# First norm in three groups, the first weights' low parts on GpSimd, three banks for the first keys, and the context products in eight portions

## The chip, the cores and the metric

The kernel runs on one core of a Trainium2 chip. The metric is the time of one execution on the device in microseconds (us), as the median of several runs. Engines in the text: TensorE (PE; its weight loads are PEld), VectorE (DVE), ScalarE (ACT), GpSimd (POOL) and SyncE (SP), whose queue issues all DMAs here.

## What is computed

A decoder layer on x of 8 batches x 128 tokens x 512 features: attention, cross-attention to a context through a low-rank projection, and a routed feed-forward part, each behind a layer norm and added to x. Cut to what the change touches:

```python
x = x + attn(layernorm(x))         # q = h @ Wq (512 x 4096), k = h @ Wk, v = h @ Wv (512 x 1024), 32 query heads, 8 key heads
                                   # o = 0.5 * sliding-window softmax(rope(q), rope(k)) v + 0.5 * gated linear attention(softmax q, softmax k, v)
x = x + xattn(layernorm(x), ctx)   # keys and values: (Wk ctx + b) @ proj_k, (Wv ctx + b) @ proj_v, 512 tokens onto 32
x = x + ffn(layernorm(x))          # 64 experts of rank 8, the top 16 of each token
```

## The kernel before

Every engine has its own written-out list of instructions, and semaphores tie them together. A step n (0 to 63) is one group of 4 query heads (k = n // 8) for one batch of 128 tokens (b = n % 8). In front of the steps stands the start, which the change rewrites; the main loop (`for n in range(-1, N)` on each engine) runs the steps in a software pipeline: step n projects queries (`project_q`), step n - 1 is turned and scored, step n - 2 mixed with values, step n - 3 projected out.

**The start.** Each batch is loaded (`xs`), its moments taken on VectorE (BN_STATS and BN_AGGR), and for four batches at once `rsqrt` on ScalarE (Ln, then Exp) and a Newton step on VectorE (four tiny operations, each waiting for the last) give the reciprocal root; `normalise` writes h. TensorE turns h (`transpose_h`, four transposes a batch, into a bank), ScalarE copies the high part (`hi_h`, float32r) and VectorE the rest (`lo_h`). Every product with h is three matmuls: high x high, high x low, low x high.

**Weights** come in units of 128 x 512 through four raw slots, in the order of `UNITS`: two of keys and values, four of Wq, then on. ScalarE rounds a unit to its high part (`hi`), VectorE subtracts for the low part (`lo`, counted on `w_ok`). SP loads unit u when unit u - 4 has its low part.

**Keys.** `project_kv(m, pair, y)` gives keys and values of one batch into half of the bank Kp; `copy_kv` moves two batches (`kall`, `v`) to memory before the next pair may write. Then for four batches (quad m): softmax of keys (`softmax_k`, `exp_k`, `sum_k`, `normalise_k`), the gate (`gate_abs`, `gate_exp`, `gate_ln`, `gate_k`, `gate_hi`, `gate_lo`), the rotation on GpSimd (`rotate_k_cos`, `_sin`, `_add`: kr, kswap, kr), two turns (`transpose_kr`, `transpose_ks`) and four `decays`, each two matmuls and an exponential on ScalarE (`exp_dec`), all in Kp one after another. `context` multiplies the context by the projections, 8 batches x 4 chunks into the bank Wp, in step 0, and then the column sums of the projections into PO.

## Time and profile before

| | us |
|---|---|
| median of 3 runs | 889.28 |
| the runs | 889.0, 891.36, 889.28 |
| the profiled execution | 884.26 |
| its span | 882.5 |
| TensorE matmuls busy | 834.2 (95%) |
| VectorE busy | 653.7 (74%) |
| GpSimd busy | 558.1 (63%) |
| ScalarE busy | 525.0 (59%) |

The span runs from the first to the last instruction of the profiled execution; 1.8 us of the profiled execution's time lie outside it. Busy times are of the whole span: the start, the steps and the end of the program have different limits. A row of a timeline gives the start, the time (of a merged group from its first start to its last end), engine, line, operation, out<-in, sizes and count, and in brackets the idle time of the engine before it and who ended it. Times of TensorE are modelled at their ends; its starts are the safer numbers.

### The profile page before, as it was taken

Reading aid. Unit: us, or ns where it says so; the run is one execution under the profiler, and the core shown is the slowest. Engines: PE = TensorE matmul, PEld = TensorE weight load, DVE = VectorE, ACT = ScalarE, POOL = GpSimd, SP = SyncE. Lnnn points to the kernel's source line nnn. Section 1 sums busy time; section 2 is a strip of 40 time slices with the busy share of each in tenths; the row PEclk is TensorE's granted clock in tenths of the full one; section 3 lists DMA queues with packets and bytes.
Section 4 is the critical chain, followed back from the end, with each engine's and each line's share of the span. In section 5 each row is a group of like instructions: output and inputs, shape, how many; then the busy total and the mean of one; then the engine's idle time right before and its main releaser. Section 6 shows DMA issues by size and latency. Waiting matters only on the chain. (4 is left out here: it accounts for less than half of the span.)

```text
span 882.5 us, 15397 instructions
## 1 busy us (share of the span) xinstructions
PE 834.2 (95%) x4956; PEld 684.5 (78%) x4956; DVE 653.7 (74%) x1276; ACT 525.0 (59%) x1386; POOL 558.1 (63%) x557
## 2 busy tenths in 40 slices
PE   4699999999999999999999999999999997899887
PEld 3688888888888888888888888888887864456555
DVE  7646878677777877787778686868787889877743
ACT  2655566566665656565656475756565545765763
POOL 0456766767676767685767685858586734755451
PEclk9999999999999999999999999999999999999999
DMA  7511011111100110011011101010101000000000
GB/s 246 150 35 48 13 50 37 31 29 38 37 25 25 36 38 25 25 36 37 25 27 47 37 13 48 25 37 13 49 1 49 1 1 1 1 13 13 13 25 36
DMA packets 26783, 31.68 MB, mean 36 GB/s; under 512 B 2624, under 2 KB 15168, under 8 KB 26704
## 3 DMA queue, kind: packets, MB, share of 16 engines
q1 hardware_dynamic: 26704, 30.70, 11.6%
q8 instruction: 41, 0.67, 0.3%
q14 instruction: 38, 0.31, 0.1%
HBM read 28.59 MB, written 2.10 MB: 35 GB/s over the span
## 5 line engine op out<-in xcount | busy, mean ns | idle before, releaser
L1764 POOL TENSOR_TENSOR qr<-qs,cst 128x512 f32<-128x512 f32 x64 | 83.1, 1299 | 148.5 <-ACT qs L1040 148.5
L1040 ACT ACTIVATE qs<-bank 128x512 f32<-128x512 f32 x64 | 38.3, 598 | 120.7 <-PE bank L570 120.7
L568 PE MATMUL bank<-wq_hi,hT_hi 128*128 128x512 f32 x256 | 109.5, 428 | 0.0
L1048 ACT ACTIVATE eq<-qs,qmx 128x128 f32<-128x128 f32 x256 | 99.7, 399 | 14.1 <-DVE qmx L1418 14.1
L635 PE MATMUL bank<-wo_hi,oF 128*128 128x512 f32 x256 | 104.6, 408 | 0.0
L570 PE MATMUL bank<-wq_hi,hT_lo 128*128 128x512 f32 x256 | 101.1, 395 | 0.0
L636 PE MATMUL bank<-wo_lo,oF 128*128 128x512 f32 x256 | 100.7, 393 | 0.0
L569 PE MATMUL bank<-wq_lo,hT_hi 128*128 128x512 f32 x256 | 100.1, 391 | 0.0
L1418 DVE TENSOR_REDUCE qmx<-qs 128x4 f32<-128x512 f32 x64 | 43.8, 685 | 74.9 <-ACT qs L1040 74.9
L529 PE MATMUL bank<-wkv_hi,hT_hi 128*128 128x256 f32 x256 | 87.2, 341 | 8.2 <-ACT v L989 3.5
L1757 POOL TENSOR_TENSOR qswap<-qs,cst 128x256 f32<-128x256 f32 x128 | 91.7, 739 | 0.0
L1770 POOL TENSOR_TENSOR qr<-qr,qswap 128x512 f32<-128x512 f32 x64 | 81.6, 1274 | 9.2
L1778 POOL TENSOR_TENSOR pw<-pw,srz 128x384 f32<-128x384 f32 x64 | 53.2, 832 | 49.4 <-DVE srz L1454 49.4
L1066 ACT ACTIVATE ob<-bank 128x512 bf16<-128x512 f32 x64 | 38.2, 597 | 68.4 <-PE bank L625 68.4
L531 PE MATMUL bank<-wkv_hi,hT_lo 128*128 128x256 f32 x256 | 73.3, 286 | 0.0
L610 PEld LDWEIGHTS bank<-qdT,dec 128*128 128x128 f32 x512 | 65.2, 191 | 10.4 <-issue 10.0
L530 PE MATMUL bank<-wkv_lo,hT_hi 128*128 128x256 f32 x256 | 73.2, 286 | 0.0
L1876 POOL TENSOR_TENSOR ex<-ex,xrz 128x512 f32<-128x512 f32 x32 | 34.4, 1075 | 58.2 <-DVE xrz L1608 58.1
L598 PEld LDWEIGHTS bank<-krT,qrT 128*128 128x128 f32 x512 | 65.6, 191 | 3.4 <-ACT qrT L1055 0.6
L625 PE MATMUL bank<-pT,v 128*128 128x512 f32 x128 | 67.4, 609 | 0.3 <-DVE pT L1468 0.3
L610 PE MATMUL bank<-qdT,dec 128*128 128x128 f32 x512 | 67.5, 275 | 0.0
L1774 POOL TENSOR_TENSOR eq<-eq,qrz 128x512 f32<-128x512 f32 x64 | 66.8, 1043 | 0.0
(212 smaller groups left out, 2330.9 us busy)
## 6 DMA issues: line engine op xcount, KB each, us to landing
raw<-in_Wq SPq DMA_DIRECT2D x32, 256.0 KB, 2.8
raw<-in_Wo SPq DMA_DIRECT2D x32, 256.0 KB, 2.7
xs<-in_x SPq DMA_DIRECT2D x8, 256.0 KB, 4.6
raw<-in_Wk SPq DMA_DIRECT2D x16, 128.0 KB, 2.3
raw<-in_Wv SPq DMA_DIRECT2D x16, 128.0 KB, 2.8
ctx_sb<-in_ctxT SPq DMA_DIRECT2D x4, 512.0 KB, 7.1
out_x<-fin SPq DMA_DIRECT2D x8, 256.0 KB, 2.0
raw<-in_AT SPq DMA_DIRECT2D x4, 256.0 KB, 2.6
```

The lines of the kernel that those rows point to most:

```text
L529: pe.matmul(to, hi[c], wkv_hi[:, c, :], start=(c == 0), stop=False)
L531: mm = pe.matmul(to, lo[c], wkv_hi[:, c, :], start=False, stop=(c == C - 1))
L568: pe.matmul(Qp[:, :], hi[c], wq_hi[k % 2][:, c, :], start=(c == 0), stop=False)
L569: pe.matmul(Qp[:, :], hi[c], wq_lo[k % 2][:, c, :], start=False, stop=False)
L570: mm = pe.matmul(Qp[:, :], lo[c], wq_hi[k % 2][:, c, :], start=False, stop=(c == C - 1))
L610: mm = pe.matmul(Lp[:, i * P:(i + 1) * P], dec[:, b, P + LO[i]:P + LO[i] + P], qdT[:, i, :], start=True, stop=True)
L635: pe.matmul(Wp[:, :], oF[:, g, :], wo_hi[k % 2][:, g, :], start=(g == 0), stop=False)
L636: mm = pe.matmul(Wp[:, :], oF[:, g, :], wo_lo[k % 2][:, g, :], start=False, stop=(g == GRP - 1))
L1048: op = act.activation(eq[:, g, :], qs[:, g, :], ACT.Exp, bias=qmx[:, g:g + 1], accum_out=qsm[:, g:g + 1])
L1757: op = pool.tensor_tensor(to[:, :, half], src[:, :, other], sin, ALU.mult)
L1764: pool.tensor_tensor(qr[:, :, :], qs[:, :, :], table(K_COS, GRP), ALU.mult).then_inc(qrope_a, 1)
L1770: pool.tensor_tensor(qr[:, :, :], qr[:, :, :], qswap[:, :, :], ALU.add).then_inc(qrope_ok, 1)
```

## The change

- **Norm.** Groups of 2, 2 and 4 batches instead of 4 and 4. On VectorE moments of later batches stand between the groups, and lo_h of a batch stands among them; TensorE turns two batches, projects keys of the first, turns two more.
- **Weights.** The low parts of the first six units (two of keys and values, the four Wq slices of head group 0) go to GpSimd (`lo_early`, counted on a new semaphore `w_early`); `split(u)` picks the semaphore. ScalarE does the high parts earlier.
- **Banks.** The first three pairs of keys use Kp, PO and PO, Lp in turn: `kv_bank(0, 0)` is Kp, (0, 1) PO, (1, 0) PO, (1, 1) Lp. Only (1, 0) waits for an earlier copy. `transpose_kr(0)` waits for the first copy alone; the context sums and the first `linear_scores` wait for the copies out of PO and Lp.
- **Queries.** project_q(0) stands on TensorE ahead of the turns of batches 4 to 7; the loops of all engines begin at n = 1, and steps -1 and 0 are written out ahead of them.
- **Context.** Three batches' products, then one at a time between the turns and decays.
- **SP.** The keys' weights are issued behind x[1] instead of behind x[3] (both versions issue them ahead of x[4]); proj and two context pieces come ahead of Wq slices 2 and 3 and of the sums' constants.
- ScalarE and VectorE do `exp_k(1)`, `gate_ln(1)`, `sum_k(1)` in the start; GpSimd does the rotation of the second quad behind that of the first queries.

```diff
+
+EARLY = 6
+GROUPS = [(0, 2), (2, 4), (4, 8)]
+CONTEXT_PARTS = 6
 
 
...
+    def split(u):
+
+        return (w_early, u + 1) if u < EARLY else (w_ok, u + 1 - EARLY)
+
+    def kv_bank(m, pair):
+        return Kp if m >= 2 else ((Kp, PO), (PO, Lp))[m][pair]
...
+        def load_context(c):
+            sp.dma_start(ctx_sb[:, c, :, :], ctxT[:, c * P:(c + 1) * P, :].rearrange("b p d -> p b d")).then_inc(ctx_in, 16)
 
         for b in range(B):
             sp.dma_start(xs[:, b, :], x[b]).then_inc(x_in[b], 16)
             if b == 1:
                 sp.dma_start(ident, consts[:, K_ID:K_ID + P]).then_inc(ident_in, 16)
-            if b == HALF - 1:
                 load(0)
                 load(1)
-        load(2)
-        load(3)
+            if b == HALF - 1:
+                load(2)
+                load(3)
         sp.dma_start(cst[:, K_COS:K_AB], consts[:, K_COS:K_AB]).then_inc(consts_in, 16)
-        sp.dma_start(dec[:, B - 1, :], consts[:, K_AB:K_ALL]).then_inc(sums_in, 16)
+        sp.dma_start(proj_sb[:, :, :], proj.rearrange("(c p) k -> p c k", p=P)).then_inc(ctx_in, 16)
+        load_context(0)
+        load_context(1)
         load(4)
         load(5)
-        sp.dma_start(proj_sb[:, :, :], proj.rearrange("(c p) k -> p c k", p=P)).then_inc(ctx_in, 16)
-        for c in range(NT):
-            sp.dma_start(ctx_sb[:, c, :, :], ctxT[:, c * P:(c + 1) * P, :].rearrange("b p d -> p b d")).then_inc(ctx_in, 16)
+        sp.dma_start(dec[:, B - 1, :], consts[:, K_AB:K_ALL]).then_inc(sums_in, 16)
+        load_context(2)
+        load_context(3)
...
         pe.wait_ge(ident_in, 16)
-        for b in range(HALF):
-            transpose_h(b)
-        pe.wait_ge(hT_lo_ok, HALF)
-        for pair in range(2):
-            for y in range(2):
-                project_kv(0, pair, y)
+        transpose_h(0)
+        transpose_h(1)
+        project_kv(0, 0, 0)
+        transpose_h(2)
+        transpose_h(3)
+        project_kv(0, 0, 1)
+        project_kv(0, 1, 0)
+        project_kv(0, 1, 1)
+        project_q(0, 0)
+        project_q(0, 1)
         for b in range(HALF, B):
             transpose_h(b)
-        pe.wait_ge(hT_lo_ok, B)
         for pair in range(2):
             for y in range(2):
                 project_kv(1, pair, y)
-
-        for n in range(-1, N):
+        transpose_kr(0)
+        context(0, 3)
+        transpose_ks(0)
+        context(3, 4)
+        decays(0, 0)
+        context(4, 5)
+        decays(0, 1)
+        context(5, 6)
+        decays(0, 2)
+        context(6, 7)
+        decays(0, 3)
+        context(7, 8)
+        context_sums()
+
+        for n in range(1, N):
...
         rsqrt(0)
-        for b in range(HALF):
-            hi_h(b)
         hi(0)
         hi(1)
+        hi_h(0)
+        hi_h(1)
         rsqrt(1)
+        hi(2)
+        hi(3)
+        hi_h(2)
+        hi_h(3)
+        hi(4)
         copy_kv(0, 0)
+        hi(5)
+        rsqrt(2)
         copy_kv(0, 1)
+        gate_abs(0)
+        gate_exp(0)
+        exp_k(0)
+        gate_ln(0)
+        copy_q(0)
         for b in range(HALF, B):
             hi_h(b)
-        gate_abs(0)
-        gate_exp(0)
-        hi(2)
-        exp_k(0)
-        gate_ln(0)
-        hi(3)
-        gate_hi(0)
-        copy_kv(1, 0)
-        hi(4)
-        hi(5)
         act.wait_ge(sums_in, 16)
         act.activation(ab[:, :], dec[:, B - 1, :], ACT.Copy).then_inc(ab_ok, 1)
+        gate_hi(0)
+        exp_q(0)
+        copy_kv(1, 0)
         copy_kv(1, 1)
+        copy_krT(0)
         hi(6)
+        gate_abs(1)
+        gate_exp(1)
+        copy_ksT(0)
         hi(7)
+        exp_dec(0, 0)
         hi(8)
-
-        for n in range(-1, N):
+        exp_dec(0, 1)
+        exp_k(1)
+        gate_ln(1)
+        exp_dec(0, 2)
+        for u in units_at(0):
+            hi(u)
+        exp_dec(0, 3)
+        act.wait_ge(cp_ps, CONTEXT_PARTS)
+        act.activation(cp[:, :, :, :], Wp[:, :].rearrange("p (b a k) -> p a b k", b=B, a=2), ACT.Copy).then_inc(cp_ok, 1)
+
+        for n in range(1, N):
...
+        dve.memset(ones[:, :], 1.0).then_inc(ones_ok, 1)
+        moment(0)
+        moment(1)
+        variance1(0)
         normalise(0)
-        for b in range(HALF):
-            lo_h(b)
-        lo(0)
-        lo(1)
-        variances(1)
+        moment(2)
+        lo_h(0)
+        moment(3)
+        variance1(1)
+        lo_h(1)
         normalise(1)
-        for b in range(HALF, B):
-            lo_h(b)
-        dve.memset(ones[:, :], 1.0).then_inc(ones_ok, 1)
+        moment(4)
+        lo_h(2)
+        moment(5)
+        lo_h(3)
+        moment(6)
+        moment(7)
+        variance1(2)
+        normalise(2)
         softmax_k(0)
-        lo(2)
+        lo_h(4)
+        lo_h(5)
         sum_k(0)
         gate_k(0)
-        lo(3)
-        lo(4)
-        lo(5)
+        lo_h(6)
+        lo_h(7)
+        max_q(0)
+        recip_q(0)
+        softmax_k(1)
         lo(6)
         lo(7)
         lo(8)
-
-        for n in range(-1, N):
+        sum_k(1)
+        for u in units_at(0):
+            lo(u)
+        decay_k(0)
+        context_bias()
+
+        for n in range(1, N):
...
+        def lo_early(u):
+            kind, k, c, _ = UNITS[u]
+            pool.wait_ge(hi_ok, u + 1)
+            source = raw[:, u % SLOTS, :]
+            if kind == "kv":
+                op = pool.tensor_tensor(wkv_lo[:, 2 * c:2 * c + 2, :], source.rearrange("p (c d) -> p c d", c=2),
+                                        wkv_hi[:, 2 * c:2 * c + 2, :].bitcast(F32), ALU.subtract)
+            else:
+                op = pool.tensor_tensor(wq_lo[k % 2][:, c, :], source, wq_hi[k % 2][:, c, :].bitcast(F32), ALU.subtract)
+            op.then_inc(w_early, 1)
+
+        pool.wait_ge(h_ok, 2)
+        lo_early(0)
+        lo_early(1)
+        pool.wait_ge(h_ok, 4)
+        for u in range(2, EARLY):
+            lo_early(u)
         pool.wait_ge(consts_in, 16)
         rotate_k_cos(0)
         rotate_k_sin(0)
         rotate_k_add(0)
         normalise_k(0)
         gate_lo(0)
-
-        for n in range(-1, N):
+        rotate_q(0)
+        normalise_q(0)
+        rotate_k_cos(1)
+        rotate_k_sin(1)
+        rotate_k_add(1)
+
+        for n in range(1, N):
```

How the instructions stand now, at two places. On ScalarE, from the copy of the first pair of keys to the gate. Before (from the second rsqrt):

```order
L946 ACTIVATE lnv<-veps 128x4
L948 ACTIVATE rstd<-lnv 128x4
L985 ACTIVATE kall<-bank 128x256
L989 ACTIVATE v<-bank 128x256
L985 ACTIVATE kall<-bank 128x256
L989 ACTIVATE v<-bank 128x256
L952 ACTIVATE hT_hi<-bank 128x4x128 x4
L995 ACTIVATE gate<-kall 128x512
L999 ACTIVATE gate<-gate 128x512
L975 ACTIVATE wq_hi_51<-raw 128x512
L1007 ACTIVATE ek<-ek 128x512
L1003 ACTIVATE gate<-gate 128x512
```

Now (the first row is the second half of the copy of the first pair; ahead of that copy stands the high part of Wq slice 2, and the wq_hi below is slice 3):

```order
L1033 ACTIVATE v<-bank 128x256
L1019 ACTIVATE wq_hi_51<-raw 128x512
L990 ACTIVATE lnv<-veps 128x4
L992 ACTIVATE rstd<-lnv 128x4
L1029 ACTIVATE kall<-bank 128x256
L1033 ACTIVATE v<-bank 128x256
L1039 ACTIVATE gate<-kall 128x512
L1043 ACTIVATE gate<-gate 128x512
L1051 ACTIVATE ek<-ek 128x512
L1047 ACTIVATE gate<-gate 128x512
L1084 ACTIVATE qs<-bank 128x512
L996 ACTIVATE hT_hi<-bank 128x4x128 x4
```

The high parts of Wq slices 2 and 3 now stand ahead of the first copy of keys and ahead of the last rsqrt, and the copy of the first queries (qs) ahead of hT_hi of batches 4 to 7; before, hT_hi of these batches stood behind the copies of keys and ahead of the gate.

On VectorE, from the last Newton steps to the low parts of h. Before:

```order
L1351 TENSOR_TENSOR newt<-rstd 128x4
L1353 TENSOR_TENSOR newt<-newt,veps 128x4
L1355 TENSOR_SCALAR newt<-newt 128x4
L1357 TENSOR_TENSOR rstd<-rstd,newt 128x4
L1362 TENSOR_SCALAR h<-xs,mv,rstd 128x512 x4
L1368 TENSOR_TENSOR hT_lo<-bank,hT_hi 128x4x128 x4
L1545 MEMSET ones 128x128
L1386 TENSOR_REDUCE kmx<-kall 128x4
L1390 TENSOR_TENSOR ek<-kall,kmx 128x512
L1381 TENSOR_TENSOR wq_lo_52<-raw,wq_hi_51 128x512
```

Now:

```order
L1412 TENSOR_TENSOR newt<-rstd 128x4
L1414 TENSOR_TENSOR newt<-newt,veps 128x4
L1416 TENSOR_SCALAR newt<-newt 128x4
L1418 TENSOR_TENSOR rstd<-rstd,newt 128x4
L1423 TENSOR_SCALAR h<-xs,mv,rstd 128x512 x4
L1447 TENSOR_REDUCE kmx<-kall 128x4
L1451 TENSOR_TENSOR ek<-kall,kmx 128x512
L1429 TENSOR_TENSOR hT_lo<-bank,hT_hi 128x4x128 x2
L1455 TENSOR_REDUCE ksm<-ek 128x4
L1459 RECIPROCAL krz<-ksm 128x4
```

The softmax of the first keys (kmx, ek) has moved from behind the four hT_lo to ahead of them, the sum and the gate stand between the first two and the last two, and the wq_lo is gone, to GpSimd, where six such subtractions (wkv_lo, wq_lo) now stand ahead of the rotation of the keys.

## Rows read from the trace of the kernel before

**Rows 1.** Busy time by stretch: five engines; two of PE alone.
```profile
20.00:30.00 10.00, 7.24 (x53) 6.71 (x52) 5.47 (x14) 4.94 (x13) 3.40 (x4) 1.00 0.85 230
...
200.00:400.00 200.00, 200.00 (x1239) 171.53 (x1238) 152.10 (x273) 123.98 (x337) 142.22 (x142) 1.00 0.11 33
...
20.00:27.00 7.00, 6.25 (x46) 5.96 (x45) 2.57 (x8) 1.97 (x8) 0.54 (x1) 1.00 1.13 301
...
16.50:21.90 5.40, 5.37 (x24) 1.00 0.84 248
22.70:25.70 3.00, 2.96 (x24) 1.00 1.20 293
```

**Rows 2.** Timeline of TensorE: start us, us, line, out<-in, count, idle before.
```profile
10.19 3.65 PE L515 MATMUL bank<-cst,h 128*128 128x128 f32 x16 [10.19 <-DVE h L1362]
...
25.73 1.91 PE L515 MATMUL bank<-cst,h 128*128 128x128 f32 x16
29.64 0.39 PE L529 MATMUL bank<-wkv_hi,hT_hi 128*128 128x256 f32 x1 [2.01 <-DVE hT_lo L1368]
...
34.53 0.39 PE L529 MATMUL bank<-wkv_hi,hT_hi 128*128 128x256 f32 x1 [1.75 <-ACT v L989]
...
47.35 7.25 PE L643 MATMUL bank<-proj_sb,ctx_sb 128*128 128x64 f32 x64
54.44 1.06 PE L648 MATMUL bank<-proj_sb,ones 128*128 128x64 f32 x8
...
55.79 0.39 PE L568 MATMUL bank<-wq_hi,hT_hi 128*128 128x512 f32 x1
56.02 0.39 PE L569 MATMUL bank<-wq_lo,hT_hi 128*128 128x512 f32 x1
```

**Rows 3.** DMA issues by line, three stretches: KB each, median us to landing.
```profile
cst<-in_consts SPq DMA_DIRECT2D x1, 576.0 KB, 6.5
...
raw<-in_Wq SPq DMA_DIRECT2D x2, 256.0 KB, 3.0
...
ctx_sb<-in_ctxT SPq DMA_DIRECT2D x1, 512.0 KB, 7.3
```

**Rows 4.** Timeline of the SP queue: when those were issued.
```profile
8.26 0.46 SPq L484 DMA_DIRECT2D cst<-in_consts  x1
...
15.81 0.93 SPq L471 DMA_DIRECT2D raw<-in_Wq  x2
...
17.26 5.37 SPq L490 DMA_DIRECT2D ctx_sb<-in_ctxT  x4
```

**Rows 5.** Timeline of VectorE, 8 to 35 us.
```profile
8.70 0.16 DVE L1351 TENSOR_TENSOR newt<-rstd 128x4 f32<-128x4 f32 x1 [0.51 <-ACT rstd L948]
...
9.49 1.92 DVE L1362 TENSOR_SCALAR h<-xs,mv,rstd 128x512 f32<-128x512 f32 x4
...
27.11 2.48 DVE L1368 TENSOR_TENSOR hT_lo<-bank,hT_hi 128x512 fp32r<-128x512 f32 x4 [4.09 <-ACT hT_hi L952]
...
31.02 0.68 DVE L1381 TENSOR_TENSOR wq_lo<-raw,wq_hi 128x512 fp32r<-128x512 f32 x1
...
33.19 1.53 DVE L1381 TENSOR_TENSOR wq_lo<-raw,wq_hi 128x512 fp32r<-128x512 f32 x1
```

**Rows 6.** Timeline of GpSimd, 26 to 36 us.
```profile
26.46 1.28 POOL L1784 TENSOR_TENSOR kr<-kall,cst 128x512 f32<-128x512 f32 x1 [26.02 <-ACT kall L985]
27.70 1.41 POOL L1757 TENSOR_TENSOR kswap<-kall,cst 128x256 f32<-128x256 f32 x2
...
32.77 1.40 POOL L1804 TENSOR_TENSOR ek<-ek,krz 128x512 f32<-128x512 f32 x1 [2.22 <-DVE krz L1398]
```

**Rows 7.** The same two engines near 744 us.
```profile
744.41 0.91 DVE L1495 TENSOR_SCALAR nt<-nt 128x4 f32<-128x4 f32 x1
...
744.24 1.06 POOL L1876 TENSOR_TENSOR ex<-ex,xrz 128x512 f32<-128x512 f32 x1 [0.38 <-DVE xrz L1608]
```

**Rows 8.** Timeline of ScalarE near 31 us.
```profile
31.13 0.63 ACT L1007 ACTIVATE ek<-ek 128x512 f32<-128x512 f32 x1 [0.90 <-DVE ek L1390]
```

More of the change, by code:

```diff
@@ L445, in banded, with fetch @@
         return pw[:, 0:NB * (P + BLK)].rearrange("p (i s) -> p i s", i=NB)[:, :, 0:to]
+    def split(u):
+        return (w_early, u + 1) if u < EARLY else (w_ok, u + 1 - EARLY)
+    def kv_bank(m, pair):
+        return Kp if m >= 2 else ((Kp, PO), (PO, Lp))[m][pair]
+    def fetch(engine, u):
+        kind, k, c, _ = UNITS[u]
+        to = raw[:, u % SLOTS, :]
+        if kind == "kv":
+            to = to.rearrange("p (c d) -> p c d", c=2)
+            for a, of in enumerate((Wk, Wv)):
+                rows = of[2 * c * P:(2 * c + 2) * P, k * D:(k + 1) * D]
+                engine.dma_start(to[:, :, a * D:(a + 1) * D], rows.rearrange("(c p) n -> p c n", p=P)).then_inc(raw_in[u % SLOTS], 16)
+        elif kind == "o":
+            engine.dma_start(to, Wo[(GRP * k + c) * P:(GRP * k + c + 1) * P, :]).then_inc(raw_in[u % SLOTS], 16)
+        elif k < KVH:
+            engine.dma_start(to, Wq[c * P:(c + 1) * P, k * GRP * D:(k + 1) * GRP * D]).then_inc(raw_in[u % SLOTS], 16)
+        else:
+            engine.dma_start(to, (AT, BT)[k - KVH][c * P:(c + 1) * P, :]).then_inc(raw_in[u % SLOTS], 16)
     def steps(n, lag):
@@ L458, in load @@
         def load(u):
[L459 removed]
             if u >= SLOTS:
[L461 to L473 removed]
+                sp.wait_ge(*split(u - SLOTS))
+            fetch(sp, u)
+        def load_context(c):
+            sp.dma_start(ctx_sb[:, c, :, :], ctxT[:, c * P:(c + 1) * P, :].rearrange("b p d -> p b d")).then_inc(ctx_in, 16)
         for b in range(B):
@@ L522, in project_kv @@
                     pe.wait_ge(dec_ok, HALF * (m - 1))
-                if pair == 1 or m == 1:
+                if pair == 1 and m >= 2:
                     pe.wait_ge(v_ok, 2 * m + pair)
-                pe.wait_ge(w_ok, NUMBER["kv", k, 1] + 1)
+                if pair == 0 and m == 1:
+                    pe.wait_ge(v_ok, 2)
+                pe.wait_ge(*split(NUMBER["kv", k, 1]))
             hi, lo = of_token(b)
-            to = Kp[:, y * 2 * D:(y + 1) * 2 * D]
+            to = kv_bank(m, pair)[:, y * 2 * D:(y + 1) * 2 * D]
             for c in range(C):
@@ L536, in transpose_kr @@
             pe.wait_ge(krope_ok, m + 1)
-            pe.wait_ge(v_ok, min(2 * (m + 1) + 2, 2 * NQ))
+            pe.wait_ge(v_ok, min(2 * (m + 1) + 2, 2 * NQ) if m else 1)
             for y in range(HALF):
@@ L566, in project_q @@
                 if b == 0:
-                    pe.wait_ge(w_ok, NUMBER["q", k, c] + 1)
+                    pe.wait_ge(*split(NUMBER["q", k, c]))
                 pe.matmul(Qp[:, :], hi[c], wq_hi[k % 2][:, c, :], start=(c == 0), stop=False)
@@ L608, in linear_scores @@
                 pe.wait_ge(lin_ok, n)
+            else:
+                pe.wait_ge(v_ok, 4)
             for i in range(NB):
@@ L633, in project_o @@
                 if b == 0:
-                    pe.wait_ge(w_ok, NUMBER["o", k, g] + 1)
+                    pe.wait_ge(*split(NUMBER["o", k, g]))
                 pe.matmul(Wp[:, :], oF[:, g, :], wo_hi[k % 2][:, g, :], start=(g == 0), stop=False)
@@ L637, in project_o, with context @@
             mm.then_inc(w_ps, 1)
-        def context():
+        def context(first, last):
             pe.wait_ge(ctx_in, 16 * (NT + 1))
-            for b in range(B):
+            for b in range(first, last):
                 for c in range(NT):
@@ L735, in _ @@
                 scores(n - 1)
-            if n == 0:
-                context()
             if steps(n, 2):
@@ L816, in begin_down @@
             else:
-                pe.wait_ge(w_ok, NUMBER["q", KVH, C - 1] + 1)
+                pe.wait_ge(*split(NUMBER["q", KVH, C - 1]))
                 pe.wait_ge(x1_ok, N)
@@ L943, in rsqrt @@
         def rsqrt(g):
-            of = slice(g * HALF, (g + 1) * HALF)
+            of = slice(*GROUPS[g])
             act.wait_ge(var_ok, g + 1)
@@ L1358, in normalise @@
             dve.wait_ge(newton_ok, 4 * g + 4)
-            for b in range(g * HALF, (g + 1) * HALF):
-                if g:
+            for b in range(*GROUPS[g]):
+                if b >= HALF:
                     dve.wait_ge(hT_ps, b - HALF + 1)
```

50 lines of the change are left out of this document (19 added, 31 removed).

## The prediction

> **What bounds the kernel now.** I read the busy time by stretch first. Between 200 and 400 us TensorE is busy for all 200.00 us, while VectorE has 152, GpSimd 142 and ScalarE 124 [rows 1]. There only TensorE's own work counts, so whatever is won or lost before it is carried to the end unless another engine runs out of its slack. The change adds no matmul, removes none and touches nothing behind the first two tokens of head group 0. So the whole question is one number: when does TensorE start the first matmul of step n = 1? Before, that is at 55.79 us [rows 2]. Ahead of it TensorE is often idle: 7.24 us busy of the ten from 20 to 30 [rows 1].
>
> Then the timeline of TensorE [rows 2]. It waits until 10.19 for the first normalised batch, 2.01 us at 29.64 for hT_lo, 1.75 at 34.53 for the bank Kp. It is slow at first too: 24 matmuls of 128x256 took 5.4 us from 16.5, and 24 of the same took 3.0 from 22.7 [rows 1]. 256 columns in 0.22 us are 1.2 GHz, the later pace (0.12) belongs to the 2.4 GHz level, though the granted-clock column prints 1.00 in both stretches [rows 1]. The change goes at each of these waits.
>
> **Pure work as a floor.** From 29.64, where keys of the second half begin, TensorE needed 26.2 us to reach 55.79 [rows 2]. Of that 2.8 us are the two halves of project_q(0) (12 matmuls, 0.23 us apart), now moved ahead, and some 6.7 us are gaps. The rest, which the new order also has behind that point: 5.8 us of keys and values (48 x 0.12), 7.1 of context, 0.9 of context sums, 0.45 for each of two turns (a quarter of the sixteen transposes in 1.91), two matmuls like project_q's, 0.4, for each of four decays [rows 2]: with restarts about 16.6 us. If every handoff in the new order is covered by context pieces of 0.9 us, step 1 starts 16.6 us after the first key matmul of the second half. I expect it: each decay needs one exponential of ScalarE, 0.6 us [rows 8], with one or two other 0.6 us operations beside it, per context piece. So what remains is when that matmul starts; it was 29.64.
>
> **The chain to it, in the new order.**
> 1. Landing of the Q weights. The queue's order up to cst holds the same bytes as before, and cst was issued at 8.26 and landed 6.5 us later, at 14.8 [rows 3, 4]. Before, Q slices 2 and 3 were issued at 15.81 on an empty queue and were there after 3.0 us, at 18.8 [rows 3, 4]. Now proj and two context pieces stand ahead: 0.13 + 1.05 MB, and 0.52 MB of the slices themselves. At the 301 GB/s of 20 to 27 us [rows 1] that is 5.7 us: slice 2 at 19.6, slice 3 at 20.5. Bounds: 18.8 if the queue is faster, 22.5 at the 230 GB/s of the whole stretch [rows 1].
> 2. ScalarE has the high part of slice 2 in front of copy_kv(0, 0), the one of slice 3 in front of the third rsqrt. At some 0.6 us for a high part and for each half of a copy at most [rows 8] slice 3 is done at 21.3 and the reciprocal root at 21.7. All before this has slack: the first transposes move up from 10.19 to about 7.3 (two batches' moments instead of four), keys of tokens 0 to 3 run from 10.3 to 21.4, part of it at 1.2 GHz, and none of it is late for step 3.
> 3. GpSimd splits slices 2 and 3 at 1.28 us each (as its kr, of the same size [rows 6]): 20.3 to 22.8. project_q(0) ends at 24.2.
> 4. Now VectorE's normalise(2) meets GpSimd. A wq_lo on VectorE took 0.68 us alone, and 1.53 when it began at 33.19 beside GpSimd's ek of 32.77 to 34.17: it ended 0.55 us behind ek's end [rows 5, 6]. So the two take turns, one whole instruction each. Operations that read a bank don't: four hT_lo in 2.48 us ran beside GpSimd's kswap [rows 5, 6]. A tiny 128x4 scale-and-add waited too: 0.91 us, until 744.24 + 1.06 had passed [rows 7]. normalise(2) has four tiny dependent operations (0.16 us alone) and four in 1.92 us [rows 5]. Behind the last split GpSimd goes straight on with the rotation of kall: 1.28, 1.41 for two, 1.28, or 3.9 us [rows 6]. Each tiny operation needs the one before it, so GpSimd slips one instruction in between every two: the fourth is done when the rotation is, at about 26.4, not 22.6. Batch 4 is normalised at 27.0, batch 7 at 28.4. Cost of the turns: 3.8 us.
>    On this sharing the Trainium skill (GPSIMD Engine Reference, 8. Key points) says that GpSimd contends with VectorE instructions that have two SBUF inputs or use a two-port mode; it gives no duration. By it three of the four tiny operations wait (two inputs), the third, with one input, only in such a mode; if not, one turn falls away and the time would be some 0.7 us lower, 882.0. The row at 744.41, an operation of just that kind, waited [rows 7], so I keep four.
> 5. VectorE kmx and ek, 0.68 each as the wq_lo alone [rows 5]: 29.7. ScalarE exp, ln, copy_q, and only then the high part of batch 4, at 0.5 to 0.6 each [rows 8]: 31.85. VectorE hT_lo 0.69: 32.55. The keys of the second half start at 32.6, three us **later** than before (29.64).
>
> **Sum.** 32.6 + 16.6 = 49.2 us for the start of step 1, against 55.79: 6.6 us earlier. The second half's matmuls start later, but project_q(0) is behind them, each pair has a bank of its own, and context fills the gaps of turns and decays. The other engines reach step 1 no worse than before: ScalarE has exp_k(1) and gate_ln(1) done, VectorE ends decay_k(0) about 1.3 us behind TensorE's start. Edits at nothing: the ones memset (0.17 us, while VectorE waits for x), the split of w_ok in two semaphores, decode of more instructions (TensorE has some six rows more). The profiled execution took 884.26 us, so it would become 877.7; the median of the runs is 5.0 higher, at 889.28, and I predict **882.7 us**.
>
> **The rivals.**
> - *The clock falls back.* TensorE has nothing between 24.2 and 27.0, then only sixteen transposes, then nothing from 29.2 to 32.6. Before, its longest gap since it was fast was 2.01 us, around transposes, and the pace held [rows 2]; gaps of 2.8 and 3.4 are not in the trace. If it falls, the keys of the second half run at 0.21 instead of 0.12 us, as from 16.5 to 21.9 [rows 1]: over a like 5.3 us it does 24 matmuls instead of 44, 2.3 us lost. Result 885.0; if it stays low up to 40 us, 3.8 us lost, 886.5. The Trainium skill (TensorE: Matmul & The Clock Gate, What's actually happening) calls the low clock the default, which activity releases; by it a fall is likelier than this trace bears out. I give it 0.26.
> - *No turns.* The tiny operations pass through and normalise(2) ends by 24.2. For it: one row only shows a tiny one waiting [rows 7]. Against it: the 1.53. Then the second half starts at 28.4, step 1 at 45.0, 10.8 us won: 878.5. Chance 0.12.
> - *Much of it is off.* Late weights (22.5) and the low clock together leave 1.2 us: 888.1, no change. Chance 0.10.
> - *Slower: the context stands in front of the Q weights.* ScalarE takes slices 2 and 3 in order before copy_kv, so every engine stands until they land. One context piece took 7.3 us from issue to landing [rows 3]. If pieces followed one another instead of overlapping, slice 3 would land at 14.8 + 2 x 7.3 + 3.0 = 32.4, 11.9 later than I have it: 5.3 us slower, 894.6. It turns into a loss once slice 3 lands behind 27.1. Against it: four pieces issued within 5.4 us from 17.26 [rows 4], at 301 GB/s together [rows 1]. Chance 0.04.
> - That the change doesn't do what it says is excluded by its code: the order is written out.
>
> **The numbers.** My forecast has 0.48: its own range is 880.5 to 884.5, by the bounds of step 1. About 0.3%, 2.7 us, is what a measurement can tell from no change. Faster by more (below 886.6): 0.48 + 0.12 + 0.24 of the clock's 0.26 = 0.84. The same: 0.02 + 0.09 = 0.11. Slower: 0.04 and 0.01 for the unknown = 0.05. The range takes in the rivals on both sides but the last two: 878.4 to 887.2.
>
> **What would show it.** First transposes near 7.3 us; wq_hi of slice 3 near 20.7; newt and rstd of the third group stretched to over a us each, between GpSimd's kr and kswap; a TensorE gap of some 3 us before the transposes of batches 4 to 7, and another one, put down to hT_lo, before the keys at 32.6; the pace of the matmuls behind it tells on the clock; from there no gap over 0.5 us; step 1 at 49.2. If slice 3 lands before 19 or the newt rows are 0.16 us, I am wrong on the slow side; if the keys' matmuls at 33 are 0.21 apart, the clock rival holds. A lead at step 1 that is not there at the end would break the claim that nothing else binds.

## The result, and the profile after

The changed kernel takes 882.05 us as the median of four runs (881.43 to 883.36), against 889.14 for the kernel before on the same chip (888.99 to 891.36): ratio 0.9927, 95% interval 0.9911 to 0.9943. The prediction was 882.7. The profiled execution took 883.36 us, its span 881.6.

The stretches that answer to [rows 1], of the profile after (five engines, then granted clock, DMA share, GB/s):

```profile
20.00:30.00 10.00, 5.14 (x25) 3.55 (x24) 7.88 (x10) 3.58 (x10) 6.38 (x6) 0.92 0.90 248
30.00:35.00 5.00, 2.29 (x11) 1.98 (x10) 2.78 (x7) 4.06 (x9) 0.55 (x1) 0.50 0.00 0
35.00:40.00 5.00, 5.00 (x30) 5.00 (x30) 1.92 (x4) 2.93 (x11) 4.86 (x6) 0.63 0.00 0
40.00:60.00 20.00, 20.00 (x153) 18.82 (x151) 10.08 (x21) 12.33 (x29) 9.25 (x10) 1.00 0.20 67
```

TensorE's timeline, beside [rows 2]:

```profile
21.91 0.50 PE L593 MATMUL bank<-wq_hi,hT_hi 128*128 128x512 f32 x1 [1.24 <-POOL wq_lo L1901]
...
27.46 2.85 PE L536 MATMUL bank<-cst,h 128*128 128x128 f32 x16 [3.33 <-DVE h L1423]
33.02 0.58 PE L554 MATMUL bank<-wkv_hi,hT_hi 128*128 128x256 f32 x1 [2.71 <-DVE hT_lo L1429]
...
52.03 0.48 PE L593 MATMUL bank<-wq_hi,hT_hi 128*128 128x512 f32 x1
```

Step 1 starts at 52.03 us, against 55.79 [rows 2]. The two large gaps are 3.33 and 2.71 us; behind 33.02 there is none (20.00 busy of the 20 us from 40). But the granted clock is 0.50 from 28.5 us, in the transposes behind the first of the two gaps, to 38.7.

The Newton step on VectorE, beside [rows 5], then what GpSimd did meanwhile:

```profile
21.94 1.19 DVE L1412 TENSOR_TENSOR newt<-rstd 128x4 f32<-128x4 f32 x1 [3.20 <-ACT rstd L992]
23.17 1.21 DVE L1414 TENSOR_TENSOR newt<-newt,veps 128x4 f32<-128x4 f32 x1
24.41 0.65 DVE L1416 TENSOR_SCALAR newt<-newt 128x4 f32<-128x4 f32 x1
25.10 0.64 DVE L1418 TENSOR_TENSOR rstd<-rstd,newt 128x4 f32<-128x4 f32 x1
25.77 3.00 DVE L1423 TENSOR_SCALAR h<-xs,mv,rstd 128x512 f32<-128x512 f32 x4
```

```profile
20.60 2.51 POOL L1901 TENSOR_TENSOR wq_lo<-raw,wq_hi 128x512 fp32r<-128x512 f32 x2 [4.84 <-ACT wq_hi L1019]
23.08 1.28 POOL L1859 TENSOR_TENSOR kr<-kall,cst 128x512 f32<-128x512 f32 x1
24.32 1.39 POOL L1832 TENSOR_TENSOR kswap<-kall,cst 128x256 f32<-128x256 f32 x2
25.86 1.26 POOL L1869 TENSOR_TENSOR kr<-kr,kswap 128x512 f32<-128x512 f32 x1
```

Each of the four tiny operations, 0.16 us alone [rows 5], ends just behind the end of one GpSimd operation: the second split at 23.11, kr at 24.36, the two kswap near 25.02 and 25.71. The first h of the four took 1.63 us by its line's durations (the others 0.54), up to 27.40, behind the end of the last kr (27.12). ScalarE starts the high parts of Q slices 2 and 3 at 19.89 and 20.95.

**Behind the start the change alters nothing.** The first step's addition to x comes 28.1 us behind the start of step 1 in both kernels (83.9 and 80.2 us). From there to the same addition of each later step the two traces agree within 0.25 us up to the sixty-first; then the changed kernel loses 1.3 to 1.4 us near 710 us, where its granted clock was 0.83 against 1.00. Behind the last addition (737.6 and 735.2) the profiled execution of before needs 144.9 us, this one 146.4. The clock falls once in both there, at some 750 and 752 us. The second addition of the cross-attention already comes 24.8 us behind the last one of the attention in the first and 26.2 in the second, and the difference stays; why a like fall cost nothing in the first is not shown. Neither loss belongs to the change: the second profile of before, below, needs 146.4 us for the same end, and before with extra matmuls loses the 1.4 us near 710.

### The profile page after: what moved, and what is told of

Its sections match the earlier page's. It is cut to its first block and busy times, and to the rows that moved or that the text cites. A ratio compares the mean times of both kernels' runs of the same rounds, so it can differ in the third digit from the quotient of the medians.

```text
span 881.6 us, 15407 instructions
## 1 busy us (share of the span) xinstructions
PE 837.1 (95%) x4956; PEld 687.3 (78%) x4956; DVE 650.9 (74%) x1275; ACT 525.3 (60%) x1388; POOL 562.9 (64%) x563
```

## Experiments

All times are compared with runs of the kernel before on the same chip. "Step 1" is the start of its first matmul in the profiled execution. The expectations stand as they were written before each run. The changed kernel's 882.05 us belongs to a set with before at 889.14, the runs below to sets with before at 888.06 to 888.73. So a difference of a us from the changed kernel is not told by the medians; where it matters, compare the ratios and their intervals (0.9911 to 0.9943 for the changed kernel).

### The kernel before once more

> The kernel before, unchanged, for a second profile. Its profiled execution took 884.26 us, its other runs 889.0 to 891.4. If TensorE's clock, in the start or at the turn to the last part, makes that difference, this profile shows it: either about 884 with a clock of 0.998 as the first, or about 889 with the granted clock under 1.00 in some stretch of 10 us. If the 5 us are noise of another kind, a profile near 889 has the same rows as the first one.

889.02 us (883.84 to 890.03, ten runs), ratio 0.9991 (0.9967 to 1.0016). Its profiled execution took 888.61 us, a span of 886.8, and shows what the first profile did not. TensorE's stretches (busy, granted clock, DMA) and timeline:

```profile
30.00:35.00 5.00, 3.27 (x23) 0.88 0.28 62
35.00:40.00 5.00, 3.70 (x22) 0.78 0.50 151
40.00:45.00 5.00, 3.31 (x10) 0.56 0.56 147
45.00:50.00 5.00, 3.88 (x13) 0.76 0.03 11
```

```profile
33.44 0.39 PE L529 MATMUL bank<-wkv_hi,hT_hi 128*128 128x256 f32 x1 [1.74 <-ACT v L989]
...
58.82 0.39 PE L568 MATMUL bank<-wq_hi,hT_hi 128*128 128x512 f32 x1
```

Behind the gap of 1.74 us at 33.44 the clock falls (low from 33.8 to 37.2 us), then again at 40.6, in the wait for the turned keys, and stays low up to 47.4. Step 1 starts at 58.82, not 55.79. The falls cost more than the 3.0 us between these: the keys of the second half had started at 28.57 here and at 29.64 in the first profile, since the clock rose earlier in the first keys. From there to step 1 it is 30.25 against 26.15 us, 4.1 more. The same code, then, has a start of 55.8 or of 58.8 us. In the largest group of runs of before, beside the second set of experiments, the three at a mean clock of 0.998 took 883.87 to 884.18 us, the 18 at 0.985 to 0.992 took 886.8 to 893.6.

### The kernel before, without idle time

```diff
+        def warm(count):
+            for i in range(count):
+                pe.matmul(Wp[:, 0:2 * D], hT_hi[:, 0, 0:P], wkv_hi[:, 0, :], start=True, stop=True)
...
+        warm(12)
         pe.wait_ge(hT_lo_ok, B)
...
+            if pair == 0:
+                warm(11)
+        pe.wait_ge(w_ok, 3)
+        warm_q(3)
```

`warm_q` is the same with 512 columns of wq_hi; 4 and 2 more of it stand around transpose_ks(0) and 3 ahead of decays(0, 2).

> The kernel before, with 23 extra matmuls of 256 columns and 12 of 512 in the gaps of its start (their result goes to a bank that nothing reads yet): behind the turns of batches 4 to 7, between the two pairs of keys, and around the turns of kr and ks. Theory: the runs of before at 887 to 893 us lose about 3 us in the start because the clock falls behind the gap near 33.4 us (step 1 at 58.82 there, 55.79 in the profile at 884.26). With no gap left it stays high: granted clock 1.00 from 25 to 50 us, step 1 at 55.8 to 56.3, and a time of 885.0 to 886.5 (3 us under 888.7). Rival 1: the few fast runs of before owe their time to something else; then step 1 comes at 56 to 58 and the time stays at 888 to 889. Rival 2: the extra matmuls are in the way (each row of them delays a real one by up to 0.23 us, some 1 us in all): 887.

886.87 us (884.59 to 890.41, ten runs), ratio 0.9993 (0.9973 to 1.0013): no difference that the runs show. In its profile (884.59 us) the granted clock is 1.00 from 20 to 60 us:

```profile
54.72 0.39 PE L568 MATMUL bank<-wq_hi,hT_hi 128*128 128x512 f32 x1
```

Step 1 at 54.72 is 4.1 us earlier than in the trace above, and all of that is won from the keys of the second half on: they start at 28.51 in this one and at 28.57 in that one, the clock having risen at nearly the same place in the first keys. Against the first profile of before it is 1.1 us earlier, which is that rise alone. So the trace bears the theory out for the start, but the runs show at most some 2 us of it (the interval's lower end, 0.9973). The profile lost 1.4 us near 710, which b0_again had not. What the unprofiled runs lost, and whether in the start, no trace shows: this stays open.

### The changed kernel, without idle time

```diff
         project_q(0, 1)
+        warm(12)
         for b in range(HALF, B):
             transpose_h(b)
+        warm(10)
```

Here `warm` has 512 columns.

> Adds 12 matmuls of 128x512 between project_q(0) and the turns of batches 4 to 7, and 10 between these and the keys of the second half, into a bank that is not in use and is overwritten later; they fill TensorE's two gaps of about 3 us and add nothing to the chain. Theory of the clock (it falls in these gaps): the keys of the second half run at 0.12 us a matmul from 33.0, step 1 starts near 49.6 instead of 52.03, 2.4 us won, and the granted clock is 1.00 from 20 to 50. Rival (the clock fell for another reason, or the lost pace was hidden by VectorE's hT_lo): granted clock still 0.57 from 30 to 40, or step 1 unchanged. Time 879.6 or 882.

879.67 us (878.99 to 880.87), ratio 0.9894 (0.9879 to 0.9909). The same stretches of TensorE:

```profile
20.00:30.00 10.00, 7.93 (x41) 1.00 0.84 233
30.00:40.00 10.00, 8.75 (x68) 1.00 0.00 0
```

```profile
49.45 0.48 PE L593 MATMUL bank<-wq_hi,hT_hi 128*128 128x512 f32 x1
```

The keys start at 32.91, as in the changed kernel (33.02), but run 0.12 us apart instead of 0.21, and step 1 starts at 49.45, 2.6 us earlier. The 22 matmuls compute nothing. So the 2.4 us of medians (882.05 to 879.67, intervals apart) are the clock.

### GpSimd waits for the norm

```diff
         for u in range(2, EARLY):
             lo_early(u)
+        pool.wait_ge(h_ok, B)
         pool.wait_ge(consts_in, 16)
         rotate_k_cos(0)
```

> GpSimd begins the rotation of the first keys only when all eight batches are normalised. Theory of the turns: the four tiny Newton operations of the third group take 0.16 us each but for the first (until the last split ends, near 23.1), batch 7 is normalised near 25.8 instead of 28.8, the keys of the second half start near 30.1 instead of 33.0, step 1 starts 2.9 us earlier than 52.03, near 49.1. If the gaps on TensorE are then short enough for the clock to hold, another 2.4 us: 46.7. Rival (no turns, the small operations are slow for another reason): the Newton rows stay over 0.6 us and nothing moves but GpSimd. Time: 3 us under the changed kernel, 879.

879.22 us (879.02 to 880.29), ratio 0.9891 (0.9875 to 0.9908). VectorE:

```profile
22.92 1.18 DVE L1412 TENSOR_TENSOR newt<-rstd 128x4 f32<-128x4 f32 x1 [4.18 <-ACT rstd L992]
24.13 0.16 DVE L1414 TENSOR_TENSOR newt<-newt,veps 128x4 f32<-128x4 f32 x1
24.33 0.17 DVE L1416 TENSOR_SCALAR newt<-newt 128x4 f32<-128x4 f32 x1
24.53 0.16 DVE L1418 TENSOR_TENSOR rstd<-rstd,newt 128x4 f32<-128x4 f32 x1
24.73 1.92 DVE L1423 TENSOR_SCALAR h<-xs,mv,rstd 128x512 f32<-128x512 f32 x4
```

With GpSimd quiet, three of the four take 0.16 us again and four batches are normalised in 1.92 instead of 3.00 us. Only the first still waits, for the last split. The stretch from rstd to the last h shrinks from 6.8 to 3.7 us. In this run the Q weights came a us later (rstd at 22.7 instead of 21.7), and the rotation, now behind h, made ek take a turn in its place (1.27 instead of 0.69 us): keys at 31.47, 1.55 earlier, and step 1 at 49.24, 2.8 earlier, since the clock, which fell here too (at 24.1 and at 30.9 us), was back at 34.3 us instead of 38.7. A wait *added* on GpSimd makes the kernel 2.8 us faster; some 1.2 of them, by step 1 against the keys' start, came through the clock.

### The split back on VectorE

```diff
         variance1(2)
+        lo(4)
+        lo(5)
         normalise(2)
...
-        for u in range(2, EARLY):
-            lo_early(u)
```

Units 0 to 3 are split on VectorE too, among the moments.

> The changed kernel with the low parts of the first six units back on VectorE (0.68 us each instead of 1.28 on GpSimd), those of Q slices 2 and 3 ahead of normalise(2). Theory (turns): GpSimd has nothing before the keys are there, so its rotation starts at 22.2 instead of 23.1; VectorE is free for the Newton step at 22.6; the four tiny operations then take turns with kr, kswap, kswap, kr and the fourth is done when the rotation is, at 26.1 instead of 25.7: nothing won, nothing lost, 881.5 to 882.6. Rival 1: GpSimd and VectorE don't meet in whole instructions, the Newton step is done at 23.3 and the rest is 2.5 us earlier: 879.5. Rival 2: VectorE becomes the bound, its 4 us of subtractions stand ahead of moments and hT_lo: a gap in the keys of the first half, normalise(2) past 27, 883.5 to 885.

882.33 us (881.1 to 882.72), ratio 0.9922 (0.9907 to 0.9937), the changed kernel's time. VectorE, and GpSimd beside it:

```profile
23.44 0.16 DVE L1412 TENSOR_TENSOR newt<-rstd 128x4 f32<-128x4 f32 x1
23.64 1.23 DVE L1414 TENSOR_TENSOR newt<-newt,veps 128x4 f32<-128x4 f32 x1
24.90 0.66 DVE L1416 TENSOR_SCALAR newt<-newt 128x4 f32<-128x4 f32 x1
```

```profile
23.56 1.29 POOL L1865 TENSOR_TENSOR kr<-kall,cst 128x512 f32<-128x512 f32 x1 [23.11 <-ACT kall L1029]
```

The first operation slipped in 0.1 us ahead of kr and took 0.16; from the second on each waits. So the turns come with the rotation as with the split. The runs don't tell this kernel from the changed one: moving the six subtractions to GpSimd is worth nothing that they show. The trace has parts on both sides. From rstd to the last h it is 6.1 us instead of 6.9, since no split stands ahead of the first tiny operation. But the Q weights came later (the high part of slice 2 at 21.11 instead of 19.89, in a trace whose queue was also later), so the keys start at 33.51, 0.5 later. Step 1 is at 51.30 even so, 0.7 earlier, because the clock was back at 36.4 us instead of 38.7.

### The Q weights ahead of the context

```diff
+        load(4)
+        load(5)
         sp.dma_start(proj_sb[:, :, :], proj.rearrange("(c p) k -> p c k", p=P)).then_inc(ctx_in, 16)
         load_context(0)
         load_context(1)
-        load(4)
-        load(5)
```

> SP issues Wq slices 2 and 3 ahead of proj and the context. Theory of the chain (the slices' landing sets the third rsqrt, ScalarE waits 4.3 us for it in order): slice 2 lands near 16.5, slice 3 near 17.5 instead of 19.9 and 20.9; normalise(2) starts near 19.3 and is nearly done before GpSimd's rotation begins; the keys of the second half start near 27 instead of 33.0 and step 1 near 46 (44 if the clock holds). Time 6 us under the changed kernel, 876. Rival (another wait takes its place, for instance the context now lands too late for the products): keys at 27, but a gap ahead of the first context product, and less than 3 us won.

879.68 us (877.96 to 880.99), ratio 0.9891 (0.9875 to 0.9907). Slice 2's high part starts at 15.50 and slice 3's at 17.12 us, instead of 19.89 and 20.95: 4 us earlier. The next wait takes most of it. VectorE:

```profile
20.05 1.30 DVE L1416 TENSOR_SCALAR newt<-newt 128x4 f32<-128x4 f32 x1
21.39 0.65 DVE L1418 TENSOR_TENSOR rstd<-rstd,newt 128x4 f32<-128x4 f32 x1
22.08 3.23 DVE L1423 TENSOR_SCALAR h<-xs,mv,rstd 128x512 f32<-128x512 f32 x4
...
28.82 1.29 DVE L1429 TENSOR_TENSOR hT_lo<-bank,hT_hi 128x512 fp32r<-128x512 f32 x2 [2.19 <-ACT hT_hi L996]
```

The moments of batches 6 and 7 end at 18.5 and are now the last to come, and kr met the third operation (1.30 us). The keys start at 29.57, 3.5 us earlier, with a gap of 3.54 us ahead of them. The clock fell in it (0.50 from 30 to 35 us), and step 1 is at 48.75, 3.3 us earlier than the changed kernel. The keys near 27 and the 876 us that I expected did not come. The rival's size did, under 3 us won, but not by its cause: there is no gap ahead of the context.

### The context in one piece

The changed kernel deals the context out in six portions (three batches, then five times one), not in eight as the title has it.

```diff
         transpose_kr(0)
-        context(0, 3)
         transpose_ks(0)
-        context(3, 4)
         decays(0, 0)
...
         decays(0, 2)
-        context(6, 7)
+        context(0, 8)
         decays(0, 3)
-        context(7, 8)
```

> The changed kernel with the context products in one piece of 64 matmuls between the third and fourth decay, as before, instead of in six portions. Theory of the prediction (context pieces cover the handoffs of turns and decays): the handoffs come open, 1.4 us between kr and ks, 0.7 before the first decay, 1.1 to 1.5 each before the second and third: 4 to 5.5 us, step 1 at 56 to 57.5 and the time 886 to 887.5, most of the gain gone. Rival: the gaps are covered otherwise, or TensorE has slack there because VectorE or GpSimd sets step 1: under 1 us lost, 882 to 883.

896.73 us (893.47 to 897.58), ratio 1.0102 (1.007 to 1.0133): neither theory. TensorE:

```profile
48.56 0.74 PE L582 MATMUL bank<-ab,g_hi 128*128 128x448 f32 x1 [0.63 <-ACT dec L1072]
...
49.47 13.75 PE L670 MATMUL bank<-proj_sb,ctx_sb 128*128 128x64 f32 x64
...
65.43 0.77 PE L593 MATMUL bank<-wq_hi,hT_hi 128*128 128x512 f32 x1
```

The handoffs came open as expected: 0.89, 1.51, 0.63 and 0.63 us, 3.7 together. But the clock fell in them, and the 64 matmuls of the context took 13.75 us instead of 7.25 [rows 2]. Their stretch has no gap, yet the clock came back only near 70 us, in step 1. Step 1 started at 65.43, 13.4 us late.

The same with the extra matmuls of the warmed kernel:

```diff
         transpose_kr(0)
+        warm(4)
         transpose_ks(0)
+        warm(6)
         decays(0, 0)
+        warm(3)
         decays(0, 1)
+        warm(3)
```

> The context in one piece as in e6_context_block, with the extra matmuls of e3_warm in the two gaps ahead of the keys and 4, 6, 3 and 3 more between kr and ks, ahead of the decays and between them, so that TensorE's gaps don't count as idle. Theory: of the 14.6 us that e6_context_block lost, the handoffs are 3.7 (0.89 + 1.51 + 0.63 + 0.63 in its trace) and the rest is the clock, which stayed at the low level from 45 us to past 70, the 64 context matmuls alone 13.75 instead of 7.25 us. With the clock held: context in 7.3 us, step 1 at 53 to 53.5 and 883 to 883.8. Rival: context products in one piece are slow by themselves behind the decays (13 us again): 889 to 890.

886.0 us (884.41 to 886.35), ratio 0.9968 (0.9946 to 0.999). TensorE:

```profile
33.72 0.39 PE L554 MATMUL bank<-wkv_hi,hT_hi 128*128 128x256 f32 x1 [0.63 <-DVE hT_lo L1434]
46.31 7.25 PE L670 MATMUL bank<-proj_sb,ctx_sb 128*128 128x64 f32 x64
```

With the gaps filled the same block takes 7.25 us. (One fall is left, from 23.8 to 27 us, behind a wait of 2.47 us for the Q weights, where no filler stands.) Step 1 is at 54.67, over a us later than I expected, 0.8 of it because the Q weights landed late again. From the first key matmul to step 1 it is 20.95 us, against 16.5 in the warmed kernel with portions. So dealing the context out covers 4.4 us of handoffs. The other 10.7 us of medians (896.73 to 886.0) are the clock, but not all of them are the portions' merit: the two gaps ahead of the keys are filled here too, and that alone was worth 2.4 us in the warmed kernel. By the traces the portions save 12.9 us from the first key matmul to step 1 (31.9 in one piece, 19.0 in the changed kernel): 4.4 of handoffs and some 8.5 of clock.

### One bank for the first keys

```diff
-        return Kp if m >= 2 else ((Kp, PO), (PO, Lp))[m][pair]
+        return Kp
```

In the changed kernel the four pairs of the two halves use Kp, PO, PO and Lp. The waits for the copies out of Kp are those of before.

> The changed kernel with all keys in the one bank Kp, as before, and the waits for the copies that go with it. Theory: the second pair of each half waits for the copy of the first. In the first half that is 0.75 us as before, but it lies ahead of the Q weights' arrival and costs nothing; in the second it is 1.75 us between the pairs and 0.8 us before transpose_kr, of which the context can cover nothing: 2.5 us, the time 884.5, and 885.5 if the clock, low in that stretch anyway, stays low longer for the gap. Rival: the kr row from GpSimd is what transpose_kr and the rest wait for, so the waits for the bank are hidden: under 0.5 us, 882 to 882.5.

883.29 us (880.85 to 885.7, ten runs), ratio 0.9944 (0.992 to 0.9969), 1.2 us above the changed kernel by the medians, but the two intervals overlap. TensorE:

```profile
21.56 0.55 PE L552 MATMUL bank<-wkv_hi,hT_hi 128*128 128x256 f32 x1 [4.19 <-issue]
...
32.36 0.38 PE L552 MATMUL bank<-wkv_hi,hT_hi 128*128 128x256 f32 x1 [0.78 <-DVE hT_lo L1427]
...
38.40 0.36 PE L552 MATMUL bank<-wkv_hi,hT_hi 128*128 128x256 f32 x1 [2.91 <-issue]
...
53.05 0.48 PE L591 MATMUL bank<-wq_hi,hT_hi 128*128 128x512 f32 x1
```

The waits are larger than I had them: 4.19 us in the first half, since ScalarE's copy stands behind the Q weights' arrival, 2.91 in the second, where it stands behind exp_q, and 0.84 ahead of kr. Yet only 1.0 us reaches step 1. TensorE then does the second pair of keys and the queries up to 29.7 us, where it stood idle before, and its last gap is 0.78 us. The clock is low from 20.2 to 27 us, ahead of the transposes, and 1.00 from there on, through the gap of 2.91 us too. So the keys start at 32.36 at the full pace: the bank's wait moves idle time.

### The first norm in groups of four

```diff
-GROUPS = [(0, 2), (2, 4), (4, 8)]
+GROUPS = [(0, 4), (4, 8)]
```

Four moments stand ahead of the first variance1.

> The changed kernel with the first norm in two groups of four batches, as before. First transposes at 10.2 instead of 7.4. Theory of the prediction (all of it has slack ahead of Q slices 2 and 3, whose landing sets the rest): keys of the first half end near 20.5 to 21.5 instead of 19.1, the queries' first half at 22, the second, for GpSimd's split, at 24.3 at the latest: 0 to 0.5 us lost, 882.0 to 882.6. Rival: the 2.8 us come through, because the keys of the first half, half of them at the low clock, end later than the splits: step 1 at 54 to 54.8, 884.5.

884.22 us (880.49 to 885.72), ratio 0.9939 (0.9916 to 0.9963), 2.2 us above the changed kernel by the medians, but the two intervals overlap. TensorE:

```profile
13.29 1.94 PE L536 MATMUL bank<-cst,h 128*128 128x128 f32 x8 [13.29 <-DVE h L1422]
...
36.38 0.58 PE L554 MATMUL bank<-wkv_hi,hT_hi 128*128 128x256 f32 x1 [3.54 <-DVE hT_lo L1428]
```

The first transposes come at 13.29, not 10.2: VectorE waited 4.04 us for x[2], which now lands behind the keys' weights. So the groups of two and the new order of loads belong together. The keys of the first half end at 26.1 us, 7 us later than in the changed kernel (19.1), and step 1 is at 54.31, as the rival has it. The keys of the second half start 3.4 us later than in the changed kernel, step 1 only 2.3 later: the clock was low here for some 3.4 us, from 36.2, instead of 10.

### All of it together

The Q weights first, GpSimd's wait, and on ScalarE:

```diff
         gate_exp(0)
+        hi_h(4)
+        hi_h(5)
         exp_k(0)
+        hi_h(6)
+        hi_h(7)
         gate_ln(0)
         copy_q(0)
-        for b in range(HALF, B):
-            hi_h(b)
```

> The changed kernel with GpSimd's rotation of the keys waiting for all of h (no turns with the Newton step), the Q weights ahead of the context in SP's queue, and on ScalarE hT_hi of batches 4 and 5 ahead of exp_k, of 6 and 7 ahead of the gate's ln. Theory: the start is one chain, Q weights, split on GpSimd, Newton step, softmax of keys, copies, hT_hi, hT_lo, and each edit takes its own piece out of it. Slice 3's high part at 17.1, newton done at 20.2, batch 7 normalised at 22.2, turns to 24.0, first hT_lo at 24.5, keys of the second half at 25.5, step 1 at 42.5 to 45: 873.5 to 876. Rival 1: the rotation, now behind h, comes late to its turn (kr at 22.2 to 26.1, softmax of keys behind it): a gap between the keys and transpose_kr or the decays gives half of it back; step 1 at 46.5, 877.5. Rival 2: below step 1 at 48.5 another engine binds (VectorE or GpSimd still busy with the start): the residual of the first step comes at 76.5, and the time is that of the earlier versions, 879.5.

872.58 us (870.72 to 874.17), ratio 0.9835 (0.9795 to 0.9875). TensorE:

```profile
24.85 0.38 PE L554 MATMUL bank<-wkv_hi,hT_hi 128*128 128x256 f32 x1 [1.60 <-DVE hT_lo L1431]
...
41.77 0.48 PE L593 MATMUL bank<-wq_hi,hT_hi 128*128 128x512 f32 x1
```

The last gap is 1.60 us, the granted clock 1.00 from 10 to 40 us, and step 1 is at 41.77, 10.3 us earlier than in the changed kernel. The first addition to x comes at 69.9, again 28.1 us behind: no other engine binds yet.

Then, with all four hi_h ahead of exp_k(0), in softmax_k on VectorE:

```diff
             dve.tensor_reduce(kmx[:, :], kall[:, :, :], AX.X, ALU.max).then_inc(kmax_ok, 1)
+            for b in between:
+                lo_h(b)
...
-        softmax_k(0)
-        lo_h(4)
-        lo_h(5)
+        softmax_k(0, (4, 5))
+        lo_h(6)
         sum_k(0)
         gate_k(0)
-        lo_h(6)
```

> Built on e5_all: hT_hi of batches 4 to 7 all ahead of exp_k on ScalarE, and hT_lo of batches 4 and 5 between the maximum and the subtraction of the softmax of keys on VectorE. In e5_all TensorE's last gap was 1.60 us, for hT_lo, which stood behind ek, and ek took 1.27 instead of 0.68 us beside GpSimd's kswap. Theory: hT_lo of batch 4 at 22.9 to 23.6, keys of the second half at 23.6 instead of 24.85, nothing behind it late (GpSimd normalises ek at 26.9 either way): step 1 at 40.6, 871.3 us, 1.2 less than e5_all. Rival: exp_k one us later makes the sum of keys, the gate and hT_lo of batches 6 and 7 late; then a gap opens inside the keys or ahead of the decays and step 1 stays at 41.8, 872.5.

871.98 us (871.22 to 872.53, five runs), ratio 0.9806 (0.9792 to 0.982). TensorE:

```profile
21.70 2.03 PE L536 MATMUL bank<-cst,h 128*128 128x128 f32 x16
24.27 0.39 PE L554 MATMUL bank<-wkv_hi,hT_hi 128*128 128x256 f32 x1 [0.54 <-DVE hT_lo L1429]
```

The keys start 0.6 us earlier and step 1 at 41.17, half of what I expected, because the transposes started 0.4 us later in this run. The version beats both kernels: 10 us under the changed one.

## Why the prediction was right, point by point

**Right, by their rows.** The first transposes (7.3 forecast, 7.38), the high part of slice 3 (done at 21.3 forecast, 21.6), project_q(0) at 24.1 (24.2), the turns (batch 4 normalised at 27.0 forecast, 27.40; the last at 28.4 and 28.77), hT_lo ahead of the keys (its operands at 31.85 forecast, its start at 32.28), the keys' start (32.6 forecast, 33.02), no gap behind it. The 16.6 us of pure work stand too: the warmed kernel needed 16.5 from its first key matmul to step 1. The mechanism of the turns is shown by GpSimd's wait: with GpSimd quiet they are gone. Their cost, 3.8 us forecast, is 3.1 in that run and about 1.0 more for the first operation's wait for the split, which stayed.

**Off inside the chain, without effect.** The fourth tiny operation was to end with the rotation (22.8 and 3.9 would give 26.7, 26.4 is written). It ended at 25.74, ahead of the last kr; the turn for that one fell to the first h, which the forecast let through in 0.6 us. The keys of the first half ended at 19.1, not 21.4, where TensorE waits anyway. And TensorE's gaps between 29.64 and 55.79 in before are 5.9 us (20.29 busy of 26.15), not 6.7; the 16.6 us don't rest on them but on the sum of the pieces.

**Wrong: the clock.** My forecast kept it high and had step 1 at 49.2; it came at 52.03. The rival that I gave 0.26 held, to half a us (51.5), and the filled gaps give its price back, 2.6 us at step 1.

**Wrong: the step "the median of the runs is 5.0 higher".** I carried the distance between the profiled execution of before (884.26) and the median over to the changed kernel. It is no constant of the measurement. The profiled execution of before was one in which the clock, once high, never fell before 740 us; the second profile of before starts step 1 3.0 us later (4.1 lost by its falls, 1.1 won by an earlier rise) and loses 1.5 in the tail. So the sum "877.7 for the profiled execution" met 883.36: 2.8 at step 1 (0.4 of it the keys' start, the rest the clock from 28.5 to 38.7 us), 1.3 near 710 and 1.5 in the tail. The median then lies below the profile, not 5.0 above. The two errors cancel, and that the number came within a us is to that extent luck: the clock rival held with its mechanism, and its own number, 885.0, missed. Between the two profiled executions that lie near their medians (888.61 and 883.36) the start is 6.8 us shorter (58.82 to 52.03). That was the size of the sum, 6.6, though both its ends are three us later than I had them; it is one trace of each.

**A claim too wide: "all before this has slack".** For the groups of two it holds with 1.2 to 1.5 us, TensorE's wait for wq_lo at 21.91; the run with groups of four, together with the new order of loads, used up more than that.

**Open.** What the unprofiled runs of the warmed kernel before lost. The groups of two with the old order of loads were not tried. What the groups of two and the banks are worth alone, the runs show only within overlapping intervals.

## What to carry to other kernels

Ask of a gap on TensorE not only how long it is but what it does to the matmuls behind it: here falls of the clock behind gaps of 1.7 and 3.3 us cost 4.1 and 2.6 us beside the gaps, and a block of small products behind four shorter ones took 6.5 us more. In another run the clock held through a gap of 2.9 us, so the gap's length alone does not tell; the clock in the trace does. Put filler that is needed anyway into handoffs, as the context portions do, before shortening them. On a chain of tiny dependent operations on VectorE, keep GpSimd quiet until it is through, even at the price of a wait: its work that was "hidden" cost 3 us. And before carrying a profile's offset to a median over to another version, look at the granted clock of that one execution; compare starts by trace, with the clock beside them, and ends by the median.

## What the runs showed of the hardware

**The turns touch one-input operations too.** In the changed kernel the 128x4 scale-and-add took 0.65 us (L1416) beside kswap, and 1.30 beside kr in the run with the Q weights first, against 0.17 alone. The addition of epsilon waited too. Of VectorE in the run with all edits together (e5_all):

```profile
17.50 0.66 DVE L1402 BATCH_NORM_STATS2 stats<-xs 128x6 f32<-128x512 f32 x1
...
18.41 0.66 DVE L1409 TENSOR_SCALAR veps<-mv 128x4 f32<-128x4 f32 x1
...
22.21 0.68 DVE L1449 TENSOR_REDUCE kmx<-kall 128x4 f32<-128x512 f32 x1
22.92 1.27 DVE L1453 TENSOR_TENSOR ek<-kall,kmx 128x512 f32<-128x512 f32 x1
```

The veps of 18.41 ends at 19.07, with GpSimd's split (to 19.04). The batch statistics at 17.50, beside the same split, and the reduction at 22.21, beside kr (22.37 to 23.65), took no longer than alone; ek did. The Trainium skill (GPSIMD Engine Reference, 8. Key points) names two SBUF inputs or a two-port mode as what contends; by that the one-input operations must have run in such a mode, which no row shows. Where they are tiny, the measured price is the rest of one GpSimd instruction each.

**The clock is not a matter of gaps alone.** In e6_context_block TensorE ran from 49.47 to 70 us without a gap at 0.50 granted, in e11_context_warm the same block ran at 1.00. What differed was what came ahead: turns and decays with open handoffs, or with matmuls of 512 columns in them and in the gaps ahead of the keys. Nor does a gap's length tell: the clock fell behind 1.74 us in the second profile of before, while the first held it through the same gap (1.75), and the run with one bank through 2.91. And one kernel differs from run to run: before at a mean clock of 0.998 took 884 us, at 0.985 to 0.992 some 887 to 894.

**The main stretch is exact.** From the first addition to x to the sixty-first, over 620 us, the other thirteen traces of this study stay within 0.3 us of the first; whatever a start wins or loses arrives there whole. Behind it a trace can still lose 1.3 to 1.6 us near 710 us and up to 3.1 in the end.
